# Two restacking transfers per head, replication on ScalarE, a distance per head, 14 dummy products and new positions in a cross-attention and expert kernel

### What is the reference?

```python
def xattn(q, k, v):                       # b, 256, 512; 8 heads along the rows
    qh = q.reshape(b * 8, 32, 512)
    kh = k.reshape(b * 8, 32, 512)
    vh = v.reshape(b * 8, 32, 512)
    qk = einsum("bdm,bdn->bmn", qh, kh) / sqrt(32)
    return einsum("bmn,bcn->bcm", softmax(qk), vh).reshape(b, 256, 512)

x = x + tanh(g_xattn[0]) * xattn(layernorm(x), ctx, ctx)
# shared expert (512 wide) and 6 routed experts (256 wide each, top 6 of 8 gates)
h = silu(xf @ Wgate + bgate) * (xf @ Wup + bup)
routed = sum_n w[n] * (h[n] @ Wdown[n] + bdown[n])
x = x + tanh(g_ffn[0]) * (routed + silu(xf @ Ws_up + bs_up) @ Ws_down + bs_down)    # xf = layernorm(x)
```

### What was edited?

Restacking takes two transfers per head, each filling parts of `kst` and `qst` at once, in place of four; the order of the parts in `prep` is changed for it, and the first transfer of a group now waits for both `k_rdy` and `q_rdy`. Replication of the reciprocal denominators (`rep`) is a piece of its own on ScalarE and no longer VectorE's. The distance between `score` and `probT` is given per head (`LAGS`), dummy products are put in by `WAIT_FILL` and `FILLS`, and all positions are new. In the split down product the tiles of the second half go in the order 3, 2, so that the tile in the bank of `ps_m` comes last.

```diff
@@ -44,7 +44,7 @@
 STACK = 3 * HR
 AUG = STACK + 1
 NS = 3
-RESTACK = 4 * 16
+RESTACK = 2 * 16
 
 SLOT = 2 * D
 KST, QST = (0, 2), (4, 6)
@@ -54,31 +54,31 @@
 NSLOT = 12
 
 
-LAG = 7
-PRESUM = 1
-
-TAILS = ((1, 1, 1, 4, 10, 13, 13, 1, 6, 14, 14, 16, 19, 21, 22),
-         (0, 0, 3, 0, 7, 12, 12, 7, 10, 14, 16, 18, 21, 27, 25),
-         (2, 4, 2, 6, 13, 16, 17, 2, 4, 15, 17, 21, 25, 34, 33),
-         (0, 0, 7, 2, 7, 10, 8, 3, 9, 10, 10, 10, 19, 20, 22))
-VALS_AT = (4, 19, 47, 64)
-STAT_AT = (2, 16, 32)
-PREP_AT = (7, 24, 35)
-STACKS = (41, 1, 2, 4)
-SMALL = 34
-BIAS = 41
-ZERO = 86
-DERIVE = 90
-SPLITS = (56, 58, 61, 73, 76, 90)
-UP_FILL = (90, 91, 83, 89)
+LAGS = (9, 9, 8, 7, 9, 8, 8, 7, 7, 8, 7, 7, 8, 7, 6, 9)
+PRESUM = 0
+
+TAILS = ((3, 4, 3, 4, 11, 11, 11, 4, 7, 9, 12, 12, 15, 19, 24, 24),
+         (2, 2, 5, 2, 7, 10, 15, 5, 12, 13, 17, 17, 22, 24, 29, 25),
+         (1, 6, 1, 9, 9, 15, 17, 4, 7, 8, 19, 20, 28, 27, 37, 37),
+         (5, 5, 5, 5, 8, 8, 6, 3, 7, 4, 12, 10, 16, 22, 22, 26))
+VALS_AT = (0, 15, 49, 58)
+STAT_AT = (1, 14, 26)
+PREP_AT = (3, 23, 40)
+STACKS = (56, 1, 3, 8)
+SMALL = 33
+BIAS = 40
+ZERO = 89
+DERIVE = 93
+SPLITS = (56, 72, 76, 86, 102, 103)
+UP_FILL = (93, 107, 89, 93)
 WARM = 22
 AHEAD = 3
-FULL = ()
-FILLS = ()
-ROWS_AT = (0, 5)
-SMALL_AT = (4, 3, 6, 5, 6, 0, 4, 0, 0, 5)
-SUP_AT = (11, 2, 7, 9)
-EXP_AT = (14, 13, 15)
+WAIT_FILL = (1, 3, 0, 1, 1, 2, 0, 0, 1, 0, 0, 0, 0, 0, 0, 0)
+FILLS = (5, 6, 4, 1, 4, 6)
+ROWS_AT = (0, 2)
+SMALL_AT = (0, 3, 2, 5, 6, 2, 4, 5, 6, 6)
+SUP_AT = (6, 10, 9, 8)
+EXP_AT = (14, 15, 13)
 
 
 HEAD = [("upG", 0), ("upG", 1), ("upU", 1), ("route3",), ("downA", 0), ("downA", 1), ("wbc", 0), ("downB", 0),
@@ -93,27 +93,22 @@
     def tail(g):
 
         return [("den", g, 0), ("value", g, 0), ("den", g, 1), ("value", g, 1), ("value", g, 2), ("value", g, 3)] + \
-            [(step, g) for step in ("outV", "sums", "denT", "denB", "resid", "stat2", "scale2", "norm2", "low2")]
-
-    def presums(g):
-
-        return NC if g in FULL else NC - 1
-
-    slots = [[] for _ in range(NH * NC + 30)]
+            [(step, g) for step in ("outV", "sums", "denT", "rep", "denB", "resid", "stat2", "scale2", "norm2", "low2")]
+
+    slots = [[] for _ in range(NH * NC + 48)]
     for h in range(NH):
         for c in range(NC):
             slots[NC * h + c].append(("score", h, c))
     for h in range(NH):
+        slots[NC * h + LAGS[h]] += [("fill",)] * WAIT_FILL[h]
         for c in range(NC):
-            slots[NC * h + LAG + c].append(("probT", h, c))
-        for c in range(1, presums(h // HG)):
-            slots[NC * h + LAG + c + PRESUM].append(("presum", h, c))
+            slots[NC * h + LAGS[h] + c].append(("probT", h, c))
+        for c in range(1, NC - 1):
+            slots[NC * h + LAGS[h] + c + PRESUM].append(("presum", h, c))
     for g in range(G):
-        last = per_group * (g + 1) - NC + LAG + NC
-        steps = zip(TAILS[g], tail(g))
-        for at, piece in steps:
-            if piece != ("den", g, 0) or g not in FULL:
-                slots[last + at].append(piece)
+        last = per_group * (g + 1) + LAGS[HG * g + HG - 1]
+        for at, piece in zip(TAILS[g], tail(g)):
+            slots[last + at].append(piece)
         slots[VALS_AT[g]].append(("vals", g))
         if g > 0:
             slots[STAT_AT[g - 1]].insert(0, ("stat1", g))
@@ -180,7 +175,7 @@
         self.units = users
         self.presums, n = {}, 0
         for h in range(NH):
-            for c in range(1, NC if h // HG in FULL else NC - 1):
+            for c in range(1, NC - 1):
                 n += 1
                 self.presums[h, c] = n
         self.summed = [max(n for (h, _c), n in self.presums.items() if h // HG == g) for g in range(G)]
@@ -222,8 +217,14 @@
 
         kst = [words(KST[b], HG * D).rearrange("p (j d) -> p j d", j=HG) for b in range(2)]
         qst = [words(QST[b], HG * D).rearrange("p (j d) -> p j d", j=HG) for b in range(2)]
+        both = arena[:].rearrange("p (s n) -> p s n", n=(QST[0] - KST[0]) * SLOT)[:, 0:2, :]
+
+        def kqst(b, j):
+            at = (KST[b] - KST[0]) * SLOT + j * D
+            return both[:, :, at:at + D]
+
         prep = [words(PREP[b], 4 * D).rearrange("p (w d) -> p w d", w=4) for b in range(2)]
-        QL, QH, KH, KL = range(4)
+        KH, QL, KL, QH = range(4)
 
         def w_slot(u):
             return words(W_RING[u % len(W_RING)], SLOT).rearrange("p (a n) -> p a n", a=2)
@@ -395,16 +396,12 @@
                 rows = slice(HR * j, HR * j + HR)
                 if j == 0:
                     sp.wait_ge(k_rdy, g)
+                    sp.wait_ge(q_rdy, g)
                 if g >= 2:
                     sp.wait_ge(t_full, (h - 2 * HG + 1) * NC)
-                sp.dma_start(kst[g % 2][0:PAIR, j, :].bitcast(F32), src[rows, KH:KL + 1, :].bitcast(F32))\
+                sp.dma_start(kqst(g % 2, j)[0:PAIR].bitcast(F32), src[rows].bitcast(F32)).then_inc(stk[h], 16)
+                sp.dma_start(kqst(g % 2, j)[PAIR:STACK].bitcast(F32), src[rows, KH:QH + 1:QH - KH, :].bitcast(F32))\
                     .then_inc(stk[h], 16)
-                sp.dma_start(kst[g % 2][PAIR:STACK, j, :].bitcast(F32), src[rows, KH, :].bitcast(F32)).then_inc(stk[h], 16)
-                if j == 0:
-                    sp.wait_ge(q_rdy, g)
-                sp.dma_start(qst[g % 2][0:PAIR, j, :].bitcast(F32), src[rows, QL:QH + 1, :].bitcast(F32))\
-                    .then_inc(stk[h], 16)
-                sp.dma_start(qst[g % 2][PAIR:STACK, j, :].bitcast(F32), src[rows, QH, :].bitcast(F32)).then_inc(stk[h], 16)
 
             def shift_row(h):
 
@@ -657,6 +654,13 @@
                     if g > 0:
                         act.wait_ge(m_full, misc[("denB", g - 1)][0] + 1)
                     nc.scalar.activation(dsb[:], ps_d[:], ACT.Copy).then_inc(d_free, 1)
+                elif kind == "rep":
+                    g = piece[1]
+                    _n, b, u = misc[("denT", g)]
+                    act.wait_ge(m_free[b], u + 1)
+                    nc.scalar.activation(dsb[:].rearrange("p (q r) -> p q r", r=HR),
+                                         rden[:].rearrange("p c j -> p (c j)").unsqueeze(2).to_broadcast((P, NC * HG, HR)),
+                                         ACT.Copy).then_inc(rep_rdy, 1)
                 elif kind == "scale2":
                     g = piece[1]
                     act.wait_ge(ln2_nb, g + 1)
@@ -760,14 +764,11 @@
                 elif kind == "denT":
 
                     g = piece[1]
-                    n, b, u = misc[piece]
+                    n, b, _u = misc[piece]
                     dve.wait_ge(m_full, n + 1)
+                    wait(dve, rep_rdy, g)
                     sums = ps_m[b][:].rearrange("p (c j r) -> p c j r", c=NC, j=HG)
                     v.reciprocal(rden[:], sums[:, :, :, 0]).then_inc(m_free[b], 1)
-                    dve.wait_ge(m_free[b], u + 1)
-                    v.tensor_copy(dsb[:].rearrange("p (q r) -> p q r", r=HR),
-                                  rden[:].rearrange("p c j -> p (c j)").unsqueeze(2).to_broadcast((P, NC * HG, HR)))\
-                        .then_inc(rep_rdy, 1)
                 elif kind == "resid":
                     g = piece[1]
                     n, b, _u = misc[("denB", g)]
@@ -967,17 +968,15 @@
                 elif kind == "den":
 
                     g, part = piece[1:]
-                    first = part == 0 or g in FULL
-                    if first:
+                    if part == 0:
                         wait(pe, d_free, g)
-                    if part == 0:
                         pe.wait_ge(t_free, HG * (g + 1) * NC)
                     else:
                         pe.wait_ge(pre_done, order.summed[g])
                     for j in range(HG):
                         ins = mm(ps_d[HR * j:HR * j + HR, :], ones_v[:],
                                  probs[:, g % 2, j, NC - 1, :] if part == 0 else presum[:, j, :],
-                                 start=first, stop=part == 1)
+                                 start=part == 0, stop=part == 1)
                     if part == 1:
                         ins.then_inc(pd_done, 1)
                 elif kind == "biasT":
@@ -1060,14 +1059,15 @@
                     u = unit_of[("down", e)]
                     pe.wait_ge(wlo_rdy, u + 1)
                     pe.wait_ge(lo_rdy, e + 1)
-                    for t in {"down": range(G), "downA": range(G // 2), "downB": range(G // 2, G)}[kind]:
+                    for t in {"down": range(G), "downA": range(G // 2), "downB": (3, 2)}[kind]:
                         if e == 0 and t == 0:
                             pe.wait_ge(v_free, G)
                             pe.wait_ge(d_free, G)
-                        elif e == 0 and t == G // 2:
+                        elif e == 0 and t == 3:
+                            pe.wait_ge(nm_rdy, NH * NC)
+                        elif e == 0 and t == 2:
                             for b in range(4 - NS):
```

(1 more changed line is left out.)

### What does the profiler show before the change?

One profiled execution on the slowest core, in us unless ns is written; L12 is line 12 of the kernel. 1 busy time (PEld: TensorE's weight loads), 2 busy tenths in 40 slices (PEclk: granted clock), 3 DMA queues, 4 the chain that ended last, 5 costly groups with the idle time before them and its releaser, 6 DMA issues.

```text
span 223.0 us, 3023 instructions; the slowest of 8 cores (218.3 to 223.0 us)
## 1 busy us (share of the span) xinstructions
PE 211.6 (95%) x1008; PEld 150.1 (67%) x1008; DVE 116.5 (52%) x212; ACT 102.7 (46%) x177; POOL 141.6 (63%) x135
## 2 busy tenths in 40 slices
PE   7979988799999999899999999999999999999994
PEld 2446735354565442697887888888888888888882
DVE  3687937557788823762985575134224214314405
ACT  4966966373877884637442423323323323323000
POOL 5486896765668999335649398675675665666010
PEclk9975899769999999999999999999999999999999
DMA  6456536464265434999970110010010010000005
GB/s 147 108 106 142 148 78 155 97 162 108 56 165 135 128 97 147 266 302 308 306 268 13 47 47 0 3 47 0 0 47 3 0 47 0 0 3 0 0 0 188
DMA packets 18274, 21.60 MB, mean 97 GB/s; under 512 B 4738, under 2 KB 10910, under 8 KB 18260
## 3 DMA queue, kind: packets, MB, share of 16 engines
q1 hardware_dynamic: 18260, 21.42, 34.7%
HBM read 14.99 MB, written 1.06 MB: 72 GB/s over the span
## 4 chain that ended last, share of the span: by engine, by line
PE 81%; DVE 8%; DMA 3%; issue 2%; ACT 2%; SPq 1%; ACTq 0%
PE ps_s L878 7%; PE ps_t L951 7%; PE ps_s L880 7%; PE ps_s L879 7%; PE ps_s L940 7%; PE ps_v L963 6%; PE ps_t L878 5%; PE ps_t L880 5%; PE ps_t L879 5%; PE ps_v L902 4%; DMA arena<-negmax 3%; PE ps_d L978 3%; DVE negmax L758 3%; PE ps_v L880 2%; PE ps_m L878 2%
## 5 line engine op out<-in xcount | busy, mean ns | idle before, releaser
L758 DVE TENSOR_REDUCE negmax<-ps_s 128x1 fp32r<-128x512 f32 x64 | 41.4, 685 | 17.2 <-PE ps_s L940 17.2
L573 POOL TENSOR_TENSOR arena<-probs,arena 128x512 fp32r<-128x512 f32 x30 | 39.1, 1307 | 13.9 <-ACT arena L685 13.9
L646 ACT ACTIVATE probs<-ps_t 128x512 f32<-128x512 f32 x64 | 36.3, 596 | 19.6 <-PE ps_t L951 19.0
L685 ACT ACTIVATE arena<-probs 128x512 fp32r<-128x512 f32 x30 | 18.9, 634 | 55.6 <-PE ps_s L880 35.8
L578 POOL TENSOR_TENSOR arena<-hv,arena 128x512 fp32r<-128x512 f32 x16 | 21.0, 1312 | 25.7 <-DVE arena L865 25.7
L940 PE MATMUL ps_s<-arena 96*128 96x512 f32 x64 | 33.9, 535 | 1.0 <-DVE negmax L758 0.9
L951 PE MATMUL ps_t<-arena 97*128 97x512 f32 x64 | 30.3, 478 | 4.0 <-DMA arena<-negmax 3.8
L940 PEld LDWEIGHTS ps_s<-arena 96*128 96x128 f32 x64 | 19.9, 314 | 14.3 <-issue 8.4
L551 POOL TENSOR_TENSOR sdn_raw<-probs 128x512 f32<-128x512 f32 x16 | 20.5, 1280 | 8.4 <-ACT probs L646 5.0
L878 PE MATMUL ps_t<-xt,arena 128*128 128x512 f32 (+1 forms) x64 | 23.5, 368 | 0.1
L878 PE MATMUL ps_s<-xt,arena 128*128 128x512 f32 (+1 forms) x64 | 23.4, 365 | 0.1
(11 more groups left out here) (168 smaller groups left out, 375.0 us busy)
## 6 DMA issues: line engine op xcount, KB each, us to landing
arena<-arena SPq DMA_DIRECT2D x24, 128.0 KB, 2.5
probs<-in_L_ffn_Wgate SPq DMA_DIRECT2D x5, 512.0 KB, 9.8
probs<-in_L_ffn_Wup SPq DMA_DIRECT2D x5, 512.0 KB, 10.4
probs<-in_L_ffn_Wdown SPq DMA_DIRECT2D x5, 512.0 KB, 11.8
arena<-arena SPq DMA_DIRECT2D x33, 64.0 KB, 2.2
wb<-w_rows SPq DMA_DIRECT2D x5, 256.0 KB, 3.1
xa<-in_x SPq DMA_DIRECT2D x4, 256.0 KB, 3.1
ct<-in_ctx SPq DMA_DIRECT2D x4, 256.0 KB, 3.3
```

Of the source, the lines that this page charges most:

```text
L573: gp.tensor_tensor(shaped(w_slot(u)[:, 1, :], src), src, shaped(w_slot(u)[:, 0, :], src).bitcast(F32), ALU.subtract).then_inc(wlo_rdy, 1)
L646: nc.scalar.activation(probs[:, g % 2, h % HG, c, :], ps_t[c % 2][:], ACT.Exp).then_inc(t_free, 1)
L758: v.tensor_reduce(negmax[:, h % HG, c:c + 1], ps_s[(h * NC + c) % NS][:], axis=AX.X, op=ALU.max, negate=True).then_inc(nm_rdy, 1)
```

### How fast was the old version?

| | |
|---|---|
| median of 3 runs | 222.83 us (222.04 to 222.88) |
| the profiled execution's own time | 224.85 us |
| span of the profile, core 7, the slowest | 223.0 us |
| spans and mean TensorE clock, cores 0, 1, 4, 5, 6 | 218.6, 218.4, 218.3, 219.0, 218.7 us; 0.975, 0.976, 0.969, 0.969, 0.976 |
| the same, cores 2, 3, 7 | 221.2, 220.0, 223.0 us; 0.961, 0.959, 0.960 |
| busy, share of the span | PE 95%, POOL 63%, DVE 52%, ACT 46% |
| chain that ended last | PE 81%, DVE 8%, DMA 3%, issue 2%, ACT 2% |
| DVE maximum of a score tile (L758) | 685 ns, 64 of them |
| PE chain piece of a score or probT product | 0.23 to 0.24 us at full clock, 0.43 us at half |
| the 22 dummy products at the start (L902) | 7.88 us |

### What did the forecast say?

TensorE was taken to bound the kernel, with short waits and two half-clock stretches in attention up to about 92 us. Sum: 222.8 - 2.5 - 2.0 - 0.9 - 0.6 + 1.5 = 218.3 us, range 214.5 to 221.8.

### What happened to the run time?

New time over old: 0.9953, so close to no change.

| | before | changed |
|---|---|---|
| median, 20 runs each | 222.72 us | 221.51 us |
| lowest and highest | 221.42 and 224.28 us | 220.92 and 222.56 us |
| ratio, with its 95% interval | | 0.9953 (0.9933 to 0.9973) |
| the profiled execution's own time and its span | 224.85 and 223.0 us | 220.92 and 219.1 us |
| first product of the expert part to the last one, in the trace | 127.2 us on every core | 126.6 us on every core |

A forecast was written before the change was run, and what follows sets the result against it.

The forecast's parts named there:

- Two transfers in place of four, and longer distances, take away the waits for shift rows and the second stretch: Attention: fewer restacking transfers and 7 to 9 slots from score to exponent save 2.0 us waits, 2.5 us half clock (41-49 us).
- The first stretch at half clock stays: Attention start, 14 to 24 us on every core: half clock moved or shortened little, as VectorE's 685 ns per score paces it.
- Replication on ScalarE, -0.9 us: Last attention group: copying on ScalarE (598 ns against VectorE's 1242) takes about 0.9 us off its 1.0 us wait.
- The bank's tile last, -0.6 us: Split down product: turning the bank's tile last removes 0.4 us of wait and the like of issue, 0.6 us.
- 14 dummies, +1.5 us: Dummy products on TensorE, 0.2 to 0.4 us each, about half falling into idle time, cost 1.5 us.

### Why was the prediction wrong?

The main cause: the change took away two stretches in which TensorE ran at half clock (at about 12 to 25 us on every core, at 41 to 49 us on three of eight) and put another one on the way. The rows of the last group, 512 KB, are now loaded at 19 us, directly ahead of a head's 384 KB of restacking and of the fourth head's shift row (its negated row maxima, 2 KB, which a DMA moves before the shifted product can start). That row then takes 4.0 us to land, TensorE waits up to 2.2 us for it, and four of the eight cores in the profile run the next 3.4 or 6.8 us at half clock. With 7 more dummy products in that wait, and nothing else altered, the ratio to the kernel before went from 0.9953 to 0.9865 (0.9838 to 0.9891), so some 2 us or more were lost to the half clock, as the dummies' own time is in that ratio. With the load moved to a gap of the queue, and the statistics of its rows moved with it, it was 0.9885 (0.9816 to 0.9954). The slowest of eight cores sets the time, and in each of 20 runs it was one with a clock of 0.982 to 0.984.

- **"Two transfers in place of four, and longer distances, take away the waits for shift rows and the second stretch", put at -4.5 us (2.5 for the stretch, 2.0 for the waits).** This is the step that failed, in its cause and in both of its terms. The cause: on the kernel before's slowest core the wait at 38 to 40 us and the half clock at 41 to 49 us did go, but not by the two transfers. Put alone into the kernel before they gave 1.0002 (0.9965 to 1.0040), and the changed kernel with four gave 0.9931 (0.9901 to 0.9961), not slower than with two. The chain of waits showed four issues of 0.58 to 1.54 us ahead of the shift row, and I counted them as the cost. The bytes behind the issues were the cost as well: with two transfers the row was issued 3.0 us earlier and took 4.0 us in place of 2.0, so that from the first issue of the restacking to the landing of the row it was 5.4 us both times. Nor, by one profile, was it the moved load: with the load back behind the sixth head, where it had stood, the row behind it took 3.3 to 4.2 us on seven cores, yet TensorE waited 0.4 us at most and kept the clock there. That leaves the new distances and positions, and which of them did it stays open. The terms: the 2.5 us weren't gained, since the stretch at 28 to 34 us took the place of the second one; the waits for shift rows fell by 1.0 us per core (2.6 to 1.6), but new waits for GpSimd (1.0 us on every core) and others took it back, and all of TensorE's waits in the attention came to 4.9 us per core where they had been 4.7 (on the slowest core of each profile 4.4 and 6.0).
- **No new wait was counted.** The diff moved the load of the last group from the sixth head to the third, and gave the fourth head no more distance between score and shifted product than it had had (7 slots), while heads 1, 2 and 5 got 9 and head 3 got 8. Both stand in the diff; I read the distances as a gain for all heads. The trace of the kernel before showed what stands behind this load: it was issued at 32.8 us, and next behind it in the queue came the small loads, the restacking and the shift row of the longest wait.
- **"The first stretch at half clock stays."** It went on all eight cores, and that brought next to nothing: without any dummies it was back (6.8 us or more of it on each core), at a ratio of 0.9935 (0.9907 to 0.9963). At 12 to 22 us VectorE is then busy for 9.0 of 10 us (core 4) with the maxima and the statistics, and in the changed kernel, at full clock, for 9.4 (core 6); between 10 and 15 us TensorE waits 0.7 us there for a maximum and 0.8 us for GpSimd. It fits that half clock is dear only where TensorE sets the pace, but the dummies' own time wasn't separated from it. At 28 to 35 us it was dear: the cores with a clock under 0.986 ended at 219.2 us on average, those at 0.997 or more at 216.3 us, a difference that holds the wait as well as the half clock behind it.
- **"Replication on ScalarE, -0.9 us."** The copy did shrink from 1242 to 624 ns. The last group's transposes wait for that copy, but the wait of 1.0 us that it was to shorten is seen on one core of eight in the profile of before, the slowest one. In the changed kernel there are 16 value products between the two transposes in place of 8, and nothing waits there on any core. A wait of one core was counted for all.
- **"The bank's tile last, -0.6 us."** The size came true: the expert part from its first to its last product took 127.2 us before and 126.6 us after, and the wait of 0.3 to 0.4 us for `w_half` (the routing weights) is gone on every core. The tile order wasn't tried alone. This is the greater part of the 1.0 us that was measured.
- **"14 dummies, +1.5 us."** There are 15. Seven further ones went with spans 1.0 us longer on cores that kept the clock, 0.14 us each, so the rate of 0.11 us each in the forecast was about right. In the changed kernel they are paid back by the early stretch that they avert, and net they are worth nothing that can be measured.

The range held the time, by 0.3 us; the forecast gain was four times the measured one. The half clock is not all of what is missing: where all eight cores kept a clock of 0.997 or more, with the load in the gap or with more dummies, single runs took 219.56 to 220.30 us, still 1.3 us or more above the forecast of 218.3. The cores of the changed kernel that kept the clock had a mean span of 216.3 us, but they reach from 215.4 to 218.2 us, and the time goes by the longest span of eight, 1.8 us on top.

On the clock the Trainium skill, in "TensorE: Matmul & The Clock Gate", section "HAM oscillation — how this bites in real kernels", tells of a kernel in which a wait for a transfer lets the clock fall, so that the work behind it starts at half rate. The traces agree for these two: granted clock 0.50 at 28 to 34 us on the core that had waited 1.7 us, 1.00 on the core that had waited 0.3 us; but a core that had waited 1.5 us kept 1.00 too.

On the queue, "DMA: Bandwidth & Descriptors" of the Trainium skill, section "Queues, rings and completion order", says that on each DMA engine descriptors are consumed in ring order. The traces agree: a shift row of the changed kernel lands in 1.9 us at the least, and in 4.0 us where it is issued right behind 896 KB.

### What carries over to other kernels?

When a small, urgent transfer shares a queue with bulky ones, count the bytes issued in the microseconds ahead of it, not the instructions that issue them; merging transfers moves the same bytes. Whoever moves a bulky load must name what stands behind it in the queue now, head by head, and how much time that piece has: one head later cost some 1 us, three heads later, in a gap, it brought about 1.5 us, though the interval of those four runs reaches down to no gain. Price a stretch at half clock by whether TensorE sets the pace in it, and read every core: with eight cores counted by the slowest, a wait that half of them turn into half clock is paid in nearly every run (here 20 of 20).

### What was unexpected of the hardware?

- The same kernel, in the same execution, loses the clock on some cores and keeps it on others: waits of 1.6 to 2.2 us were followed by half clock, one of 1.5 us was not, and in two further kernels (more dummies in the wait, the load in a gap) waits of 0.9 and of 1.3 us were.
- The restacking transfers of 128 and 64 KB of the kernel before landed in 2.5 and 2.2 us (medians), those of 256 and 128 KB of the changed kernel in 3.8 and 3.7 us. With 0.6 to 0.7 us from one issue to the next, a head's parts are complete some 4.1 us after the first issue with four transfers (3 x 0.62 + 2.2) and some 4.4 us with two (0.70 + 3.7), an estimate from these medians: hardly sooner, if at all.
- Eight dummy products of 0.24 us each in a wait of up to 2.2 us were enough to keep the clock on 7 of 8 cores in the profile, and in the three other runs every core's mean clock was 0.997 or more.
